# Softmax row sums on VectorE in one reduction over two heads, in place of ScalarE's accumulation

**Profile.** The page is one execution under the profiler, slowest core; times in us unless marked ns, Lnnn a source line. Parts: engine busy times, 40 slices in busy tenths (PEclk is TensorE's granted clock), DMA queues, the critical chain, the costliest instruction groups (busy, mean ns, idle before and its releaser), DMA issues. The chain is left out here.

```text
span 693.5 us, 13926 instructions
## 1 busy us (share of the span) xinstructions
PE 566.4 (82%) x4138; PEld 407.2 (59%) x4138; DVE 412.2 (59%) x1281; ACT 353.8 (51%) x1124; POOL 327.9 (47%) x379
## 2 busy tenths in 40 slices
PE   2423699999965899999899999999986569999970
PEld 1323478787743556666566666566645447787860
DVE  4777345554554687667776777666734653444435
ACT  3241266766632556666466655565564315666640
POOL 4453477777325245445444544445302035777750
PEclk9999899999987899999999999999999978999995
DMA  8411113312306676676566665766510001121215
GB/s 261 117 47 43 34 47 103 101 50 50 97 15 111 123 157 122 126 132 128 105 116 131 128 132 115 130 130 135 110 32 15 1 17 37 52 54 50 53 41 182
DMA packets 76230, 62.90 MB, mean 91 GB/s; under 512 B 42176, under 2 KB 60992, under 8 KB 76160
## 3 DMA queue, kind: packets, MB, share of 16 engines
q0 software_dynamic: 15232, 27.02, 20.5%
q1 hardware_dynamic: 58816, 33.96, 19.3%
q10 hardware_dynamic: 2112, 1.05, 0.5%
HBM read 20.18 MB, written 8.26 MB: 41 GB/s over the span
## 5 line engine op out<-in xcount | busy, mean ns | idle before, releaser
L943 ACT ACTIVATE scratch<-bank,neg_max 128x80 f32<-128x80 f32 x256 | 81.6, 323 | 108.9 <-DVE neg_max L1320 108.7
L873 ACT ACTIVATE hidden<-bank 128x512 f32<-128x512 f32 x110 | 65.5, 598 | 94.4 <-PE bank L468 52.9
L1550 POOL DMA_INDIRECT y_rows<-values,to_row x78 | 76.9, 985 | 47.3 <-DVE values L1273 29.3
L1574 POOL DMA_DIRECT2D hidden<-hidden x64 | 56.0, 1016 | 81.2 <-DVE hidden L1313 79.6
L1543 POOL DMA_INDIRECT values<-x_rows,from_row x78 | 77.2, 990 | 35.6 <-issue 23.5
L1313 DVE TENSOR_TENSOR hidden<-bank,tables 128x512 f32<-128x512 f32 x96 | 65.8, 687 | 24.9 <-DMA scratch<-hidden 8.6
L1265 DVE TENSOR_TENSOR h_lo<-bank,h_hi 128x512 fp32r<-128x512 f32 x78 | 53.9, 691 | 44.8 <-ACT h_hi L909 44.8
L630 PE MATMUL bank<-w,h_hi 128*128 x312 | 79.0, 331 | 0.8 <-DVE values L1273 0.8
L1320 DVE TENSOR_REDUCE neg_max<-bank 128x2 f32<-128x160 f32 x128 | 41.2, 322 | 57.9 <-PE bank L691 56.3
L632 PE MATMUL bank<-w,h_lo 128*128 x312 | 69.4, 222 | 0.0
L1574 POOL DMA_DIRECT2D scratch<-hidden x44 | 37.7, 1002 | 54.0 <-DVE scratch L1313 53.9
(11 more groups left out here) (155 smaller groups left out, 1290.0 us busy)
## 6 DMA issues: line engine op xcount, KB each, us to landing
hidden<-hidden POOLq DMA_DIRECT2D x64, 128.0 KB, 3.0
k_mem<-hidden SPq DMA_DIRECT2D x64, 128.0 KB, 3.0
values<-v_staged SPq DMA_DIRECT2D x128, 64.0 KB, 3.3
scratch<-hidden POOLq DMA_DIRECT2D x44, 128.0 KB, 3.9
values<-weights SPq DMA_DIRECT2D x18, 256.0 KB, 3.7
onehot_mem<-y_rows SPq DMA_DIRECT2D x20, 128.0 KB, 2.8
q_rot<-hidden POOLq DMA_DIRECT2D x20, 128.0 KB, 4.1
values<-pm_v SPq DMA_DIRECT2D x16, 128.0 KB, 4.3
```

The costliest lines, as they stand in the source:

```text
L873: nc.scalar.activation(hidden[:, u % SR, :], bank[at][:], ACT.Silu).then_inc(hid_silu, 1)
L943: nc.scalar.activation(probs[s % PR][:, h * KEYS:(h + 1) * KEYS], bank[2 + s % 2][:, h * KEYS:(h + 1) * KEYS], ACT.Exp, bias=neg_max[:, s ...
L1550: nc.gpsimd.indirect_dma_start(out=y_rows[f], in_=y_block[n % YR], in_offset=None, out_offset=bass.IndirectOffsetOnAxis(ap=to_row[:, b:b + ...
L1574: nc.gpsimd.dma_start(out[to_rows], crossing[j][from_rows], accum_op=ALU.add).then_inc(crossed[j], 16)
```

**Timings so far.**

| | before |
|---|---|
| median of 3 executions | 697.47 us (693.95 to 699.38) |
| the profiled execution, its own time | 695.32 us |
| its span in the profile | 693.5 us |
| TensorE (PE) busy | 566.4 us, 82% |
| VectorE (DVE) busy | 412.2 us, 59% |
| ScalarE (ACT) busy | 353.8 us, 51% |
| GpSimd (POOL) busy | 327.9 us, 47% |

**Computes.**

```python
scores = jnp.einsum('bhid,bhjd->bhij', q, k) * dh ** (-0.5)
i = jnp.arange(SEG)[:, None]
j = jnp.arange(SEG + p)[None, :]
mask = (j < p) | (j - p <= i)
scores = jnp.where(mask, scores, NEG_INF)
attn = jax.nn.softmax(scores, axis=-1)
out = jnp.einsum('bhij,bhjd->bhid', attn, v)
```

**Change tried.** ScalarE's two exponentials of a slot no longer write row sums (`accum_out`). VectorE makes the sums of both heads with one reduction over the exponentials in SBUF, where before it took the reciprocal. The reciprocal moves to the head of `normalise`, behind a wait for the sum, and the product waits for the reciprocal through `link` (an increment of VectorE's own semaphore and a wait for it). A semaphore is renamed.

```diff
             def exps(s):
...
                 for h in range(2):
                     nc.scalar.activation(probs[s % PR][:, h * KEYS:(h + 1) * KEYS], bank[2 + s % 2][:, h * KEYS:(h + 1) * KEYS],
-                                         ACT.Exp, bias=neg_max[:, s % 4, h:h + 1],
-                                         accum_out=row_sum[:, s % 4, h:h + 1]).then_inc(exp_done, 1)
+                                         ACT.Exp, bias=neg_max[:, s % 4, h:h + 1]).then_inc(exp_done, 1)
...
-            def invert_sums(s):
+            def sum_rows(s):
                 dve.wait_ge(exp_done, 2 * (s + 1))
-                nc.vector.reciprocal(row_inv[:, s % 4, :], row_sum[:, s % 4, :]).then_inc(inv_ready, 1)
+                nc.vector.tensor_reduce(row_sum[:, s % 4, :], probs[s % PR].rearrange("p (h k) -> p h k", h=2), AX_X,
+                                        ALU.add).then_inc(sum_ready, 1)
 
             def normalise(s):
-                dve.wait_ge(inv_ready, s + 1)
+                dve.wait_ge(sum_ready, s + 1)
+                link(nc.vector.reciprocal(row_inv[:, s % 4, :], row_sum[:, s % 4, :]))
                 rows = probs[s % PR].rearrange("p (h k) -> p h k", h=2)
                 nc.vector.tensor_tensor(rows, rows, row_inv[:, s % 4, :].unsqueeze(2).broadcast_to([P, 2, KEYS]),
                                         ALU.mult).then_inc(p_ready, 1)
...
                 if 0 <= s - 1 < ALL:
-                    invert_sums(s - 1)
+                    sum_rows(s - 1)
                     normalise(s - 1)
```

More of the change, by code:

```diff
@@ L306, in macaron @@
         crossed = [sem(f"crossed{i}") for i in range(2)]
-        s_made, max_ready, exp_done, inv_ready, p_ready = (
-            sem("s_made"), sem("max_ready"), sem("exp_done"), sem("inv_ready"), sem("p_ready"))
+        s_made, max_ready, exp_done, sum_ready, p_ready = (
+            sem("s_made"), sem("max_ready"), sem("exp_done"), sem("sum_ready"), sem("p_ready"))
         t_made, t_copied, av_done, o_raw, wout_done, yatt_copied = (
```

**Outcome.** Run time went up by 2.1%.

The changed kernel takes 709.82 us (median of 4 runs, 707.31 to 711.18) against 696.38 us for the kernel before, measured beside it. The ratio is 1.0207, with a 95% interval of 1.0164 to 1.0251: the change costs 13.4 us, about 2%. Medians are over all executions and ratios over fast ones alone (those within 1.5% of the fastest of their kernel), so a ratio can differ from the quotient of the medians by some tenths of a per cent.

A forecast was written before the change was run, and what follows sets the result against it. TensorE, busy 97.22 of 100 us, was taken to set the attention stage's pace. A loss of 32 x 0.38 = 12 us through the bank, less 3 us from ScalarE, gave +9 us: 706 us, range 697 to 718.

The forecast's parts named there:

- The mechanism: Attention stage: VectorE's added work fits on average, but its fixed order delays the rotation freeing the one bank TensorE's projections need.
- about 89 as forecast: VectorE, middle of the attention stage: 0.38 us more per slot takes its busy time from 71 to about 89 us in 100.
- The delay for one slot: VectorE, each slot: 0.32 us for the new sum plus a gap of some 0.06 us for the reciprocal's wait, 0.38 us.
- The share of slots that pass the delay on: TensorE waiting for the rotation's bank: about one slot in four passes 0.38 us on, 32 x 0.38 = 12 us.
- The sum, +9: Whole kernel: 12 us lost through the bank's release, less 3 us given back by ScalarE, +9 us.
- The relief of ScalarE: Two accumulator reads of 196 ns per slot removed; by TensorE's recorded wait for copies, the stage gains at most about 3 us.
- The way to the other side: Slack ahead of the projections swallows the sum and ScalarE's earlier exponentials bring copies forward, ending at about 694 us.

**Why the prediction was right, and where its terms were off.**

The main cause of the measured outcome: VectorE's new sum stands in its fixed order ahead of the rotation, and the rotation frees the only PSUM bank for projections, so TensorE, which is the pace of the stage, starts projections later. TensorE's wait for rotations rose from 15.8 to 27.9 us, and the attention stage grew by 13.1 us. With VectorE's added work alone, ScalarE's accumulation kept, the kernel took 714.5 us against 696.4. With the bank-freeing rotation merely moved ahead of the sum, reciprocal and product in every second slot, the changed kernel went from 709.8 to 692.4 us, while VectorE did the same work and the wait for rotations fell to 8.5 us. A smaller part of the 13 us is TensorE's clock: in the profiled executions it was at its lower level (1.2 GHz) for about 14 us of the stage, 7 before, which is worth some 3 us by an estimate from the distances of its matmuls at the two levels.

- Forecast: 706 us and slower. Measured: 709.8, in the range. The forecast was +9 us on 697.5, the outcome +13.4 on 696.4.
- The mechanism was named rightly: a load of VectorE that fits on the average, and a loss through the bank's release. VectorE was busy 77.5 of 100 us in the middle of the stage, not about 89 as forecast; that step counted the gap of the wait as busy time, where the added busy time was 0.30 us per slot (38.3 us over 128), and took as many slots to fit into 100 us as before, where TensorE's waits made them fewer (41 maxima and 788 matmuls in that stretch, 44 and 842 before).
- The delay for one slot was sized well: 0.38 us forecast (0.32 for the sum, 0.06 for the further wait), 0.36 measured from the start of a maximum to that of the rotation. The sum took 308 ns. Its two parts came out otherwise. On the median of the stage the reciprocal starts 0.34 us after the sum that it waits for; behind a maximum of the same size, whose result nothing on VectorE waits for, the next operation starts after 0.24 us. So of the added time about 0.24 us is the operation and 0.10 the wait for its result, by this comparison. The wait between reciprocal and product is not new, both kernels have it: the product starts 0.20 us after the reciprocal, 0.18 before. By the page VectorE: DVE Perf Modes of the Trainium skill (section "The DRAIN you can't avoid"), a semaphore after each VectorE operation costs nothing extra over a chain without them. The trace does not agree with that here, with its 0.34 against 0.24 us.
- The share of slots that pass the delay on was forecast as one in four, 32 x 0.38 = 12 us before any relief, and TensorE's wait for rotations did grow by 12.1 us. But the one in four was a guess, and that it came so near is in part luck. The forecast looked at the waits recorded at the matmuls, 2.7 us in 200 us, but the same stall is mostly recorded at the weight load: over the stage 15.8 us there in the kernel before, in 32 waits for 64 projections. If each of these 32 passes on 0.35 us in full, that is 11.2 us (an estimate), near the measured growth; the waits became 40.
- The sum, +9 against +13.4, was short because it had no term beside the bank. The clock's part was some 3 us by the estimate above, and the transposes' wait for the product grew by 1.3 us. With VectorE's added work alone the kernel lost 18.1 us and not 12; its runs also had a lower mean clock, 0.930 against 0.943, and how much of the loss came with that is not shown. The parts can't be added up to the last microsecond, as other waits of TensorE became shorter.
- The relief of ScalarE was sized at 3 us at most. With the accumulation dropped from the kernel before and no sum made anywhere, so with a softmax that is not divided, the kernel took 692.0 us against 696.4: 4.3 us, with an interval that just reaches zero. So the bound is neither confirmed nor refuted. With VectorE's sum present the accumulation came with 4.7 us, but there the clock differed as well (0.930 against 0.941).
- The way to the other side, that slack swallows the sum and ScalarE's relief wins (694 us), did not come: the slack ahead of the projections was not there. With the rotation moved ahead the changed kernel reaches 692.4 us, but the same move gives the kernel before 688.3, so the sum on VectorE still loses 4.2 us.

**What to carry to other kernels.**

When work is added to an engine that isn't full, look at what stands behind it in the engine's fixed order and who waits for that: here 0.35 us in each slot, ahead of a bank's release, raised TensorE's wait for the bank by 12 us and cost the kernel 13, with the engine that got the work busy 77.5 of 100 us. Look at the granted clock before two runs a few microseconds apart are explained by their edit: one and the same kernel, the one before, took from 691 us at a mean clock of 0.949 to 701 us at 0.938. Read the pacing engine's waits at its weight loads as well as at its matmuls before sizing the slack. A control with the same reorder in the old kernel is needed before a reorder is credited with repairing a change: 8 of the 17 us that the reorder gave here, it gave without the change too.

**What was unexpected of the hardware.**

An accumulator read of ScalarE is recorded with 196 ns, and two of them a slot made 0.39 us of expected relief. ScalarE's timeline for one slot before:

```profile
480.67 0.33 ACT L943 ACTIVATE scratch<-bank,neg_max 128x80 f32<-128x80 f32 x1 [1.04 <-DVE neg_max L1320]
480.89 0.19 ACT L943 ACTIVATION_READ_ACCUMULATOR scratch<-bank,neg_max 128x1 f32 x1
480.99 0.32 ACT L943 ACTIVATE scratch<-bank,neg_max 128x80 f32<-128x80 f32 x1
481.20 0.20 ACT L943 ACTIVATION_READ_ACCUMULATOR scratch<-bank,neg_max 128x1 f32 x1
481.29 0.37 ACT L951 ACTIVATE probs_t<-bank 80x256 f32<-80x256 f32 x1
```

And one after:

```profile
409.17 0.55 ACT L943 ACTIVATE scratch<-bank,neg_max 128x80 f32<-128x80 f32 x2 [1.91 <-DVE neg_max L1319]
409.60 0.37 ACT L950 ACTIVATE probs_t<-bank 80x256 f32<-80x256 f32 x1
```

The records overlap. From the first exponential to the copy behind it, it was 0.62 us and is 0.43: two reads together cost 0.19 us of ScalarE's time, half of their recorded durations. So the row sums through ScalarE cost about 0.1 us for each head, and the one sum on VectorE, with the wait for its result, 0.34 us for both.
